# A loop over batches written out on every engine, with waits on constants

### Which function is being tuned?

```python
y = layernorm(x, ln_w, ln_b)
q, k, v = y @ wq, y @ wk, y @ wv                     # per head
scores = q @ k.T / sqrt(8) + causal
attn = softmax(scores) @ v
z = layernorm(x + (attn @ wo + x))
f = z @ W.T + b + z @ (up_aux @ (lora_up @ (lora_down @ down_aux))).T
out = layernorm(z + f)
```

### What does the change do?

The loop over batches 8 to 27 becomes 20 steps written out in the program on each engine. The steps keep the loop's shorter list of waits (`thin=True` makes `static` false), but the values waited for, the ring slots' batches and the DRAM addresses are now constants, so no register is computed and no branch is taken. The `alone` increments go on VectorE (four a batch: `norm_aggregate`, two `divide`, `scale_ff`) and on GpSimd (seven a batch: `rstd`, `normalize_x`, `split_maxima`, four `mask`). SyncE keeps its own.

```diff
 class Iteration:
-    def __init__(self, eng, base, u, cache):
+    def __init__(self, eng, base, u, cache, thin=False):
         self.eng, self.base, self.u, self.cache = eng, base, u, cache
-        self.static = isinstance(base, int)
+        self.static = not thin
...
         c = self.u + offset + 1
         if self.static:
             return per * min(max(0, self.base + c), BATCHES + extra)
-        if (c, per) not in self.cache:
-            self.cache[c, per] = self.eng.snap((self.base + c) * per if per > 1 else self.base + c)
-        return self.cache[c, per]
+        return per * (self.base + c)
...
-    with eng.Fori(LOOP_FROM, LOOP_TO - RING + 1, RING) as base:
-        cache = {}
+    for base in range(LOOP_FROM, LOOP_TO, RING):
         for u in range(RING):
-            step(Iteration(eng, base, u, cache))
+            step(Iteration(eng, base, u, {}, True))
...
                 c = columns(it, o)
-                if not it.static:
-                    alone(pool, "pool")
                 pool.tensor_scalar(ve[:, c], mv[p][:, c, 1:2].rearrange("p n o -> p (n o)"), EPS, None, ALU.add)\
                     .then_inc(s_ve, 1)
...
                 pool.wait_ge(s_exp[GROUP * group + GROUP - 1], it.done(o))
-                if not it.static:
-                    alone(pool, "pool")
...
                 if it.static:
                     dve.wait_ge(s_aT, it.done(o - 1))
-                if not it.static:
-                    alone(dve, "dve")
```

### What does the profiler show before the change?

The page is one execution under the profiler, slowest core; times in us unless marked ns, Lnnn a source line. Parts: engine busy times, 40 slices in busy tenths (PEclk is TensorE's granted clock), DMA queues, the critical chain, the costliest instruction groups (busy, mean ns, idle before and its releaser), DMA issues.

```text
span 438.5 us, 15678 instructions
## 1 busy us (share of the span) xinstructions
PE 416.6 (95%) x5555; PEld 336.0 (77%) x5555; DVE 386.4 (88%) x1054; ACT 334.4 (76%) x861; POOL 309.2 (71%) x397
## 2 busy tenths in 40 slices
PE   4878999999999999999999999999999999999994
PEld 2456677888788888888888888888888888887762
DVE  3999987999898999999999999999999999988664
ACT  2206777788888888888888888888888888887871
POOL 6947667767677777777777787777777778755663
PEclk9969999999999999999999999999999999999998
DMA  3564666665765756756765666666776765664111
GB/s 84 147 159 136 168 184 158 167 154 169 185 184 152 184 167 171 183 168 178 189 189 170 165 170 180 170 171 161 184 191 164 181 180 150 166 172 126 45 45 37
DMA packets 77865, 69.12 MB, mean 158 GB/s; under 512 B 9291, under 2 KB 68482, under 8 KB 77826
## 3 DMA queue, kind: packets, MB, share of 16 engines
q1 hardware_dynamic: 77250, 68.49, 58.6%
q10 hardware_dynamic: 576, 0.13, 0.1%
HBM read 47.07 MB, written 20.99 MB: 155 GB/s over the span
## 4 chain that ended last, share of the span: by engine, by line
PE 82%; DVE 5%; DMA 5%; SPq 3%; issue 3%; ACT 1%; POOL 0%; POOLq 0%; ACTq 0%; DVEq 0%
PE pv_bank L1268 19%; PE score_bank L1249 12%; PE bank L1281 10%; PE bank L1276 8%; PE max_bank L1235 7%; PE max_bank L1231 6%; PE max_bank L1236 6%; PE score_bank L1250 6%; PE bank L1338 4%; PE bank L1339 3%; DMA kx<-k_rows 2%; DVE rowmax L958 2%; DMA qx<-mT 1%; DVE kx L865 1%; PE bank L1350 1%
## 5 line engine op out<-in xcount | busy, mean ns | idle before, releaser
L958 DVE TENSOR_REDUCE rowmax<-max_bank 128x2 f32<-128x512 f32 (+1 forms) x384 | 245.8, 675 | 13.9 <-PE max_bank L1236 8.0
L572 ACT ACTIVATE probs<-score_bank 128x384 f32<-128x384 f32 x512 | 222.3, 491 | 40.2 <-PE score_bank L1250 28.1
L469 POOL TENSOR_SCALAR_AFFINE_SELECT probs<-probs 128x1024 f32<-128x1024 f32 x127 | 137.8, 1094 | 60.1 <-ACT probs L572 59.8
L1249 PE MATMUL score_bank<-qx,kx 74*128 74x256 bf16 x512 | 120.3, 273 | 1.2 <-DMA qx<-mT 1.1
L1250 PE MATMUL score_bank<-qx,kx 74*128 74x128 bf16 x512 | 101.8, 218 | 0.0
L1268 PE MATMUL pv_bank<-probs,v_ext 128*32 128x256 f32 x2032 | 97.3, 329 | 0.0
L1235 PE MATMUL max_bank<-kx,qx 128*128 128x128 bf16 x512 | 87.6, 223 | 4.2 <-DVE rowmax L958 3.9
L1236 PE MATMUL max_bank<-kx,qx 74*128 74x128 bf16 x512 | 87.2, 222 | 0.0
L1268 PEld LDWEIGHTS pv_bank<-probs,v_ext 128*32 128x32 f32 x2032 | 56.4, 109 | 31.6 <-issue 6.3
L1235 PEld LDWEIGHTS max_bank<-kx,qx 128*128 128x128 bf16 x512 | 48.9, 99 | 16.8 <-DVE rowmax L958 6.9
L436 POOL TENSOR_SCALAR xhat<-xa,mv,rs 128x128 f32<-128x128 f32 x62 | 51.7, 842 | 5.2 <-POOL rs L432 4.2
(11 more groups left out here) (112 smaller groups left out, 604.3 us busy)
## 6 DMA issues: line engine op xcount, KB each, us to landing
kx<-k_rows SPq DMA_DIRECT2D x192, 96.0 KB
qx<-q_rows SPq DMA_DIRECT2D x128, 96.0 KB
qx<-q_rows SPq DMA_DIRECT2D x64, 104.0 KB
q_rows<-parts SPq DMA_DIRECT2D x32, 192.0 KB, 2.1
k_rows<-parts SPq DMA_DIRECT2D x32, 192.0 KB, 2.4
xa<-in_x SPq DMA_DIRECT2D x32, 128.0 KB, 3.6
k_rows<-parts SPq DMA_DIRECT2D x32, 128.0 KB, 2.3
xr<-in_x SPq DMA_DIRECT2D x32, 128.0 KB, 2.2
```

The lines of the kernel that those rows point to most:

```text
L469: pool.affine_select(out=t, in_=t, compare_op=ALU.is_ge, fill=0.0, base=0, pattern=[[0, GROUP * NB], [1, P]], channel_multiplier=-1)\
L572: act.activation(probs[:, h, 0:PW], score_bank[SCORE_BANK[h]][:, 0:PW], ACT.Exp, scale=SCALE / Q_SCALE)\
L958: dve.tensor_reduce(to, of, AX.X, ALU.max).then_inc(s_mread[unit], 1)
L1249: pe.matmul(b[:, 0:SEQ], k[0:SCORE_ROWS, i, 0:P], q[0:SCORE_ROWS, i, :], start=True, stop=True)
```

### How long did it take before?

| | |
|---|---|
| time, median of 3 runs (lowest, highest) | 443.94 us (441.67, 444.19) |
| profiled execution: time / span | 440.36 us / 438.5 us |
| granted TensorE clock, mean | 0.989 |
| busy PE / DVE / ACT / POOL | 416.6 / 386.4 / 334.4 / 309.2 us |
| instructions recorded | 15678 |
| instruction queues q8 and q14 | 22 and 17 packets, 0.36 and 0.14 MB |
| DMA moved | 69.12 MB |
| chain that ended last | PE 82%, DVE 5%, DMA 5%, SP's queue 3%, issue 3% |

### Faster or slower?

The edit cost 0.93% of the run time.

The kernel takes 447.28 us (445.24 to 447.73, 7 runs) where the kernel before takes 442.25 us (441.67 to 444.19, 7 runs): 1.0093 times as long, with a 95% interval of 1.0067 to 1.012. The profiled execution took 447.58 us. The kernel is slower by 0.9%, against a forecast of about 1 us less.

A forecast was written before the change was run, and what follows sets the result against it. The prediction took TensorE to bound the kernel where the change acts. From 443.94 us it subtracted 0.4 us of loop cost and 0.57 us at the loop's entry, giving 443.0 us, range 440.2 to 447.5 us.

The forecast's parts named there:

- TensorE bounds the kernel, and the register waits and the branch cost it almost nothing: Batches 8 to 27: TensorE busy throughout; loop costs at most 0.02 us a batch, 0.4 us over 20 batches.
- The entry to the loop costs 0.57 us, which comes back: Batch ending at loop entry, 129.80 to 142.57 us, takes 12.77 us; if entry delays it, about 0.57 us returns once.
- The lone steps lie off the path: Four a batch on VectorE, seven on GpSimd: TensorE does not wait for these engines there, so removal gains nothing.
- the rival: Fetching straight code adds 0.34 us a batch, 6.8 us over 20, about 451 us; "smaller chance", slower by over 1% 0.20.
- should show in every such batch: Ground against fetch cost: written-out batch from 117.60 to 129.80 us takes 12.20 us and shows none.
- the sum: Whole kernel: 443.94 - 0.4 - 0.57, about 443 us.

### Why was the prediction wrong?

The main cause: written out, TensorE's program has to be fetched while it runs, about one 16 KB packet in 9 us, where the loop fetched none after its first pass. Such a packet can hold up a DMA issue of SyncE that falls on it, by up to 1.4 us. The load of xr had some 0.5 us to spare; between 145 and 385 us it came too late nine times, by 5.8 us in all, and z, and behind it TensorE's transpose of z, came late with it. Six of the nine loads stood behind a held issue (3.3 us). The other three were issued on time and their own transfer was slow, 3.3 to 3.9 us instead of 2.0 to 2.4 us; an instruction packet was under way in two of them, as in two such loads of the kernel with TensorE alone written out (3.7 and 4.0 us), but that the packet slows them is not shown by a run. With TensorE alone put back into its loop the kernel took 442.27 us (before 442.76 us in the same runs); with TensorE alone written out, 451.82 us; with everything written out but xr loaded some 5 us earlier, 442.53 us, although the same packets were fetched.

- "TensorE bounds the kernel, and the register waits and the branch cost it almost nothing" held for the loop. Its batches took 12.21 us on average from 154.78 to 386.72 us, and batches of the written-out kernel that nothing delays take 12.17 to 12.21 us, so the change gains at most 0.04 us in such a batch. The prediction had 0.02 us.
- "The entry to the loop costs 0.57 us, which comes back" failed. The 12.77 us batch that ended at the loop's entry was an early case of the loss. SyncE's queue in the kernel before shows it, there and one batch later:

```profile
134.30 1.43 SPq L289 DMA_DIRECT2D q_rows<-parts  x1
...
147.05 0.37 SPq L289 DMA_DIRECT2D q_rows<-parts  x1
```

  The store took 1.43 us instead of 0.37 us, and z waited 0.4 us for xr, most of the 0.57 us. The change did not remove this; it exposed 16 more batches to it, those of the loop's later passes.
- "The lone steps lie off the path" stands as far as it was tried: with them put back the kernel took 449.13 us, no faster than the whole change.
- The step that decided the outcome is the dismissal of the rival. The prediction named the fetching of straight code and priced it at 0.34 us a batch, 6.8 us in all, from five batches already written out ahead of the loop; the measured cost from the first z to the last is 5.4 us, and 5.0 us between the medians. It then set the rival aside because a fetch "should show in every such batch", and one batch showed none. But the packets come once in some 9 us, a batch in 12.2 us, and a packet costs something only where it delays a transfer that has little time to spare. An intermittent cost has quiet batches; one of them does not refute it. The longest of the five batches, 13.22 us from 104.38 to 117.60 us, showed the whole way in the chain of the kernel before, a held store, the load of xr and z:

```profile
108.64 1.34 SPq L289
...
111.96 2.33 DMA xr<-in_x
...
114.37 0.43 DVE z L990
```

  That the price came near the measured cost is partly luck. The loop fetched as well in its first pass, six 16 KB packets from 142 to 192 us, and lost nothing: its four batches took 12.20 to 12.24 us. Over all nine batches with fetches the mean is 12.40 us, which makes 3.2 us for the 16 batches that the change adds.
- The prediction looked for the cost on TensorE, the engine whose code it is. There it is not found: its waits put down to issue are 3.8 us on one line after, 4.0 us before. The cost arises at SyncE's DMA issues and at a transfer; issues are not counted as busy, so it does not show in a table of busy times, only in SyncE's queue and in the chain.
- The measured 447.28 us lies just inside the stated range, up to 447.5 us, and within 1% of the kernel before. That is luck: the sum led to a faster kernel, and nothing in it but the rival set aside led to a slower one.

The Trainium skill, Runtime: NRT & Kernel Launch, section Instruction fetch mechanics, says that an engine's instruction memory is refilled in 16 KiB blocks by a DMA queue that the sequencer drives itself, that the cost is mostly hidden, and that kernels prefer full unrolling where possible. This case agrees on the block for TensorE (44 packets, 0.72 MB) and on the hiding for TensorE itself. It differs on the other engines, whose packets were of 8 KB (28 packets, 0.23 MB); for the neighbour that issues the data's DMAs the cost was not hidden, and the loop was the faster form by 0.9%.

That the packets hold up the issues is read from the overlap of the two; how they do it is not shown. The Trainium skill, DMA: Bandwidth & Descriptors, section Queues, rings and completion order, says that a DMA engine drains a whole packet of one queue before it turns to another. A 16 KB packet took 0.9 to 2.0 us in the trace, of the size of the delays, which would fit; no run here tested it.

### What carries over to other kernels?

Writing out the loop added instruction traffic on the DMA side, 22 more packets of 16 KB, and the delay arose at the engine that issues transfers, not at the one whose code grew. So compare the packets of the instruction queues, and look for stretched issues on the issuing engine's queue. Where some steps are written out already, price the change by the mean of all that fetch, and follow each long one to its releaser before calling it an edge effect. A transfer that lands with half a microsecond to spare is worth trying earlier in the queue's order; with xr moved up, the looped code took 0.996 times the kernel before and the written-out code 0.9988, and the two can't be told apart by their intervals.

### What did the runs show of the hardware?

- A DMA issue of SyncE that usually takes 0.3 to 0.6 us took up to 1.9 us while a 16 KB instruction packet of another engine was under way. Written out, all 11 issues over 0.9 us between 190 and 385 us overlapped such a packet, 11 of 21 packets; with TensorE looped there was one, on the only 16 KB packet, and none on the 11 packets of 8 KB.
- A loop of four batches, some 1,400 matmuls and weight loads of TensorE a pass, ran without a fetch after its first pass: one 16 KB packet in 195 us, against 21 written out.
- A load of 128 KB that lands in 2.0 to 2.4 us in the loop took 3.9 us with a 16 KB instruction packet early in its transfer; another, with such a packet from 201.29 us in its last microsecond, landed in 2.3 us.
